# Condition step in 64-row tiles on pairs of batches, with work moved from VectorE to GpSimd and ScalarE and new orders on all engines

## What was changed

The condition step works on pairs of batches: each group of 128 rows is taken as two row halves, each with its own 64-column block, so one 128x128 fp32 matmul becomes four of 64x64x64 that write two banks. The bias matmul becomes two of 256 columns. The low parts of the key, query and value weights, the key bias and the condition's bias rows are made on GpSimd; the casts of the mask, the Hadamard matrix and the identity on ScalarE. The key weights come ahead of the query weights as places in the ring, the second half of x is loaded by the queue of the weights, behind the first three batches, and four filler matmuls are left of seven. The PSUM plan and the orders of TensorE, ScalarE, VectorE and GpSimd are new.

```diff
-W_Q, W_K, W_V, W_OUT, W_GU = 0, 1, 2, 3, 4
+W_K, W_Q, W_V, W_OUT, W_GU = 0, 1, 2, 3, 4
...
-KEEP_WARM = 7
+KEEP_WARM = 4
...
-        cond_blk = prob[1][:, 0:2].rearrange("p i r k -> p (i r k)").rearrange("p (g j d) -> p g j d", j=SLOTS, d=T)
+        cond_blk = prob[1][:, 0:1].rearrange("p i r k -> p (i r k)").rearrange("p (g f d) -> p g f d", f=2, d=T)
...
-        banks = [ctx.enter_context(nc.psum_tensor(f"bank{i}", [P, HT], F32)) for i in range(8)]
+        all_banks = ctx.enter_context(nc.psum_tensor("bank", [P, 8, HT], F32))
+        banks = [all_banks[:, i, :] for i in range(8)]
...
-            if n <= W_V:
-                eng.wait_ge(w_lo_first, n + 1)
-            else:
-                eng.wait_ge(w_lo_made, n - W_V)
+            eng.wait_ge(w_lo_made, n + 1)
...
+        def conditioned_tiles(s, c):
+
+            return [("xc", 0, c), ("xd", 0, c)] if s == 0 else [("xc", 1, 0), ("xc", 1, 1)]
+
+        def conditioned_part(s, c):
+
+            low, high = (TILES[name][0] for name in conditioned_tiles(s, c))
+            at = s * c * (HT // 2)
+            pair = all_banks[:, low:high + 1:high - low, at:at + HT // 2]
+            return pair.rearrange("p h (g k) -> p g h k", g=GROUPS)
+
+        def by_slot_pair(ap):
+            return ap.rearrange("p (g h k) -> p g h k", g=GROUPS, h=2)
 
...
             for n in range(STAGES):
                 load_weights(n)
+            sp.dma_start(x_slot[1], x_slots[:, GROUPS:2 * GROUPS, :]).then_inc(x_loaded[1], 16)
...
             def conditioned(s, c):
-                ps = claim("xc", s, c)
                 pe.wait_ge(blk_made, s + 1)
                 pe.wait_ge(x_loaded[s], 16)
+                for name, half_, m in conditioned_tiles(s, c):
+                    if s == 0 or c == 0:
+                        claim(name, half_, m)
                 for g in range(GROUPS):
-                    pe.matmul(ps[:, g * P:(g + 1) * P], x_slot[s][:, g, c * P:(c + 1) * P],
-                              cond_blk[:, s * GROUPS + g], start=(g == 0), stop=False, skip_group_check=True)
+                    for u in range(2):
+                        for h in range(2):
+                            ps = tile(*conditioned_tiles(s, c)[h])
+                            rows_, at = slice(64 * h, 64 * h + 64), (s * c * GROUPS + g) * 2 * T
+                            pe.matmul(ps[64 * u:64 * u + 64, at:at + 2 * T],
+                                      x_slot[s][rows_, g, c * P + 64 * u:c * P + 64 * u + 64],
+                                      cond_blk[rows_, s * GROUPS + g], start=(s * c == 0 and g == 0), stop=False,
+                                      skip_group_check=True)
 
             def conditioned_bias(s, c):
                 pe.wait_ge(ones_made, 1)
                 pe.wait_ge(fbias_made, s + 1)
-                full(pe.matmul(tile("xc", s, c)[:, :], ones[:, :], fbias[:, s * BH:(s + 1) * BH, :], start=False,
-                               stop=True, skip_group_check=True), "xc", s, c)
+                of_half = fbias[:, s * BH:(s + 1) * BH, :].rearrange("n (g h j) d -> n h g (j d)", g=GROUPS, h=2)
+                for h, name in enumerate(conditioned_tiles(s, c)):
+                    ps = tile(*name)[:, s * c * (HT // 2):(s * c + 1) * (HT // 2)]
+                    last = pe.matmul(ps, ones[:, :], of_half[:, h], start=False, stop=True, skip_group_check=True)
+                    if s == 0 or c == 1:
+                        full(last, *name)
+
+            def wait_conditioned(s, c):
+                wait_read(pe, "xc" if s else "xd", s, c)
 
             def projected(name, n, s, m):
                 w = weights(n)
                 ps = claim(name, s, m)
                 for c in range(DC):
-                    wait_read(pe, "xc", s, c)
+                    wait_conditioned(s, c)
                     last = both([ps], unit(w, m * DC + c), rows(act_hi, act_lo, c, [s]), c == 0, c == DC - 1)
...
             key(0, 0)
             query(0, 0)
+            conditioned(1, 0)
+            conditioned(1, 1)
+            conditioned_bias(1, 0)
+            conditioned_bias(1, 1)
             key(0, 1)
-            conditioned(1, 0)
             scores(0, 0)
-            conditioned_bias(1, 0)
-            conditioned(1, 1)
-            conditioned_bias(1, 1)
+            key(1, 0)
             query(0, 1)
-            key(1, 0)
+            key(1, 1)
             scores(0, 1)
             query(1, 0)
             v(0, 0)
-            key(1, 1)
+            scores(1, 0)
             v(0, 1)
-            scores(1, 0)
-            values(0, 0)
             query(1, 1)
             v(1, 0)
+            values(0, 0)
+            v(1, 1)
             values(0, 1)
             scores(1, 1)
             project(0, 0, 0, 1)
             project(0, 1, 0)
             project(0, 1, 1)
-            v(1, 1)
...
-            for s in range(HALVES):
-                act.dma_start(x_slot[s], x_slots[:, s * GROUPS:(s + 1) * GROUPS, :]).then_inc(x_loaded[s], 16)
+            act.dma_start(x_slot[0], x_slots[:, 0:GROUPS, :]).then_inc(x_loaded[0], 16)
+
+            def constants():
+                act.wait_ge(matrix_loaded, 16)
+                act.activation(had[:, :], matrix[:, 0:P], ACT.Copy).then_inc(had_made, 1)
+                act.wait_ge(ident_summed, 1)
+                act.activation(ident_bf[:, :].rearrange("p (a r) -> p a r", r=T), ident_rows[:, :].unsqueeze(1)
+                               .to_broadcast([P, SLOTS, T]), ACT.Copy).then_inc(ident_made, 1)
+
+            act.wait_ge(const_loaded, 16)
+            act.activation(causal_bf[:, :, :], const[:, C_CAUSAL:C_CAUSAL + T].unsqueeze(1)
+                           .to_broadcast([P, 16, T]), ACT.Copy).then_inc(causal_made, 1)
 
             def split_weights(n):
...
             def conditioned_hi(s, c):
-                wait_full(act, "xc", s, c)
-                act.activation(act_hi[:, c, half(s)], tile("xc", s, c)[:, :], ACT.Copy).then_inc(xc_hi_made, 1)
+                for name in conditioned_tiles(s, c):
+                    wait_full(act, *name)
+                done = act.activation(by_slot_pair(act_hi[:, c, half(s)]), conditioned_part(s, c), ACT.Copy)
+                if s == 0:
+                    free(done, "xc", s, c)
+                else:
+                    done.then_inc(xc_hi_made, 1)
 
...
-            split_weights(W_Q)
             split_weights(W_K)
             conditioned_hi(0, 0)
+            conditioned_hi(0, 1)
+            split_weights(W_Q)
             split_weights(W_V)
-            conditioned_hi(0, 1)
             keys(0, 0, 0, 1)
+            queries(0, 0)
+            constants()
             split_weights(W_OUT)
-            queries(0, 0)
-            keys(0, 1, 0, 1)
-            split_weights(W_GU)
             conditioned_hi(1, 0)
             conditioned_hi(1, 1)
+            split_weights(W_GU)
+            keys(0, 1, 0, 1)
+            exps(0, 0)
+            keys(1, 0, 0, 1)
             queries(0, 1)
-            exps(0, 0, 1)
-            keys(1, 0, 0, 1, 2, 3)
+            keys(1, 0, 2, 3)
+            exps(0, 1)
             spread_slots(0, 0)
+            queries(1, 0)
...
             dve.wait_ge(index_loaded, 16)
-            dve.tensor_copy(index_f[:, :], index_i[:, :]).then_inc(setup, 1)
             dve.wait_ge(const_loaded, 16)
-            dve.wait_ge(setup, 1)
-            dve.tensor_tensor(onehot_slot[:, :, :], idx_slot.unsqueeze(2).to_broadcast([P, NG, N]),
+            dve.tensor_tensor(onehot_slot[:, :, :], index_i[:, 0:NG].unsqueeze(2).to_broadcast([P, NG, N]),
                               const[:, C_NROW:C_NROW + N].unsqueeze(1).to_broadcast([P, NG, N]),
                               ALU.is_equal).then_inc(setup, 1)
+            dve.tensor_copy(idx_row, index_i[:, NG:NG + B]).then_inc(setup, 1)
 
             def condition_product(s):
-                dve.wait_ge(setup, 2)
+                dve.wait_ge(setup, 1)
                 dve.tensor_tensor(cond_prod[s], cond_all.unsqueeze(1).to_broadcast([P, GROUPS, T, N]),
                                   onehot_slot[:, s * GROUPS:(s + 1) * GROUPS, :].unsqueeze(2)
                                   .to_broadcast([P, GROUPS, T, N]), ALU.mult).then_inc(prod_cond, 1)
 
...
                 dve.wait_ge(sel_made, s + 1)
                 dve.tensor_tensor(cond_blk[:, g], cond_sel[:, g].unsqueeze(2)
-                                  .to_broadcast([P, GROUPS, SLOTS, T]),
-                                  const[:, C_SLOT:C_SLOT + SLOTS].unsqueeze(1).unsqueeze(3)
-                                  .to_broadcast([P, GROUPS, SLOTS, T]), ALU.mult).then_inc(blk_made, 1)
-
-            def condition_bias(s):
-                b = slice(s * BH, (s + 1) * BH)
...
+                if s == 0:
+                    wait_read(dve, "xc", s, c)
+                else:
+                    dve.wait_ge(xc_hi_made, DC)
+                free(dve.tensor_tensor(by_slot_pair(act_lo[:, c, half(s)]), conditioned_part(s, c),
```

(215 more changed lines are left out.)

7 lines of the change are left out of this document (removed), and 23 rows, old and new, of the table EARLY_BANKS.

## The computation

```python
# x (32, 32, 256); itok (32,) in 0..7; fside (8, 32)
def cond(x, subjects, weights, bias):          # per batch: one of 8 matrices 32x32, over the time axis
    out = einsum('bct,bcd->bdt', x, weights[subjects])
    return out + bias[subjects][:, :, None]
def attn(x):                                   # 16 heads of 16, causal, scale 1/16
    q, k, v = split(x @ W_qkv + b_qkv)
    return softmax(mask(q k^T / 16)) v @ W_out + b_out
def cond2(x):                                  # LoRA linears, one adapter (rank 16) per batch, I = 1024
    h = silu(lora(x, Wg, Ag, Bg)) * lora(x, Wu, Au, Bu)
    return lora(h, Wd, Ad, Bd)
def ffn(x):
    return einsum('bsh,dh->bsd', fwht(silu(x @ W1.T) * (x @ W3.T)), W2)
x = x + attn(cond(x, itok, cond_weights, fside))
x = x + ffn(cond2(x))
```

## Baseline

| what | value |
|---|---|
| profiled execution | 214.37 us, span 212.6 us |
| TensorE busy (matmuls) | 206.2 us, 97% |
| VectorE, ScalarE, GpSimd busy | 96.7, 93.1, 104.9 us |
| granted TensorE clock | 0.999 |
| chain that ended last | TensorE 88%, VectorE 3%, DMA 3%, ScalarE 3%, issue 1% |
| low part of a weight batch on GpSimd | 21 of 128x512, mean 1294 ns |

### Profiler output for the unedited kernel

The page is one execution under the profiler, slowest core; times in us unless marked ns, Lnnn a source line. Parts: engine busy times, 40 slices in busy tenths (PEclk is TensorE's granted clock), DMA queues, the critical chain, the costliest instruction groups (busy, mean ns, idle before and its releaser), DMA issues.

```text
span 212.6 us, 5689 instructions
## 1 busy us (share of the span) xinstructions
PE 206.2 (97%) x2265; PEld 164.8 (78%) x2265; DVE 96.7 (45%) x175; ACT 93.1 (44%) x162; POOL 104.9 (49%) x120
## 2 busy tenths in 40 slices
PE   7799999899999999999999999999999999999994
PEld 3467788588777878787888788788888888888894
DVE  3799998897557973020220300067922222220211
ACT  2356889585957042351450460324666664420000
POOL 4005788269656340827643458002599999440000
PEclk9999999999999999999999999999999999999999
DMA  5950056726430362041210451201011000000211
GB/s 152 393 209 3 5 143 159 208 57 173 116 90 15 91 189 74 0 114 24 62 29 23 122 233 33 69 0 33 19 49 54 0 0 0 0 3 0 99 49 49
DMA packets 16265, 16.68 MB, mean 78 GB/s; under 512 B 1776, under 2 KB 13040, under 8 KB 15984
## 3 DMA queue, kind: packets, MB, share of 16 engines
q1 hardware_dynamic: 15808, 15.26, 23.5%
q10 hardware_dynamic: 432, 1.07, 1.6%
HBM read 15.27 MB, written 1.05 MB: 77 GB/s over the span
## 4 chain that ended last, share of the span: by engine, by line
PE 88%; DVE 3%; DMA 3%; ACT 3%; issue 1%; SPq 0%; ACTq 0%
PE bank L484 25%; PE bank L486 23%; PE bank L488 23%; PE bank L641 8%; DMA raw<-w_stream 3%; PE bank L681 2%; DVE aux_lo L1144 1%; PE bank L558 1%; PE bank L584 1%; ACT k_x L843 1%; PE bank L613 1%; PE bank L503 1%; ACT aux_hi L878 1%; PE bank L539 1%; PE bank L538 1%
## 5 line engine op out<-in xcount | busy, mean ns | idle before, releaser
L1391 POOL TENSOR_TENSOR h_lo<-tmp_b,h_hi 128x512 fp32r<-128x512 f32 x32 | 42.6, 1353 | 40.7 <-ACT h_hi L892 40.7
L484 PE MATMUL bank<-act_hi,w_hi 128*128 128x512 f32 x144 | 52.7, 402 | 0.1
L486 PE MATMUL bank<-act_lo,w_hi 128*128 128x512 f32 x144 | 51.1, 391 | 0.0
L488 PE MATMUL bank<-act_hi,w_lo 128*128 128x512 f32 x144 | 50.9, 389 | 0.0
L1214 DVE TENSOR_TENSOR tmp_b<-bank,tmp_a 128x512 f32<-128x512 f32 x32 | 20.7, 684 | 61.7 <-ACT tmp_a L899 35.7
L1344 POOL TENSOR_TENSOR w_lo<-raw,w_hi 128x512 fp32r<-128x512 f32 x21 | 27.0, 1294 | 20.2 <-ACT w_hi L827 20.2
L484 PEld LDWEIGHTS bank<-act_hi,w_hi 128*128 128x128 f32 x144 | 27.0, 188 | 8.1 <-issue 1.9
L899 ACT ACTIVATE tmp_a<-bank 128x512 f32<-128x512 f32 x32 | 17.3, 592 | 33.0 <-PE bank L641 28.8
L488 PEld LDWEIGHTS bank<-act_hi,w_lo 128*128 128x128 f32 x144 | 27.0, 188 | 5.9
L486 PEld LDWEIGHTS bank<-act_lo,w_hi 128*128 128x128 f32 x144 | 27.0, 188 | 5.1
L892 ACT ACTIVATE h_hi<-tmp_b 128x512 fp32r<-128x512 f32 x32 | 19.7, 632 | 19.9 <-DVE tmp_b L1214 19.9
(11 more groups left out here) (98 smaller groups left out, 252.0 us busy)
## 6 DMA issues: line engine op xcount, KB each, us to landing
raw<-w_stream SPq DMA_DIRECT2D x24, 256.0 KB, 3.5
b_own<-w_stream SPq DMA_DIRECT2D x32, 128.0 KB, 3.0
k_x<-x_slots ACTq DMA_DIRECT2D x2, 512.0 KB, 6.7
resid<-x_feat SPq DMA_DIRECT2D x1, 1024.0 KB, 8.1
tmp_a<-w_t SPq DMA_DIRECT2D x1, 1024.0 KB, 4.8
out_feat<-tmp_b SPq DMA_DIRECT2D x3, 256.0 KB, 2.1
a_down_raw<-w_stream SPq DMA_DIRECT2D x1, 512.0 KB, 3.9
b_down<-w_stream SPq DMA_DIRECT2D x32, 16.0 KB, 2.0
```

What stands on the lines that cost most here:

```text
L484: pe.matmul(ps[:, :], w[0], x_hi, start=start, stop=False)
L486: pe.matmul(ps[:, :], w[0], x_lo, start=False, stop=False)
L488: last.append(pe.matmul(ps[:, :], w[1], x_hi, start=False, stop=stop))
L1391: pool.tensor_tensor(lo, tmp_b[:, n % 4, :], f32(hi), ALU.subtract).then_inc(prod_split, 1)
```

## On the chip

New time over old: 0.9937, so faster.

The changed kernel takes 212.98 us (212.89 to 213.00, four runs) against 214.31 us for the kernel before in the same session: a ratio of 0.9937, with a 95% interval of 0.9922 to 0.9951. That is 1.3 us faster, about half of the 2.5 us that were forecast. The span of the profiled execution falls from 212.6 to 211.1 us, and the granted clock is 1.000.

The account below looks back on a forecast made before the run. The prediction took TensorE to bound the kernel: 1.8 us from the earlier start, less 0.3 us for the query low part, plus 1.0 us of saved condition steps, gave 2.5 us, thus 214.1 - 2.5 = 211.6 us, range 209.4 to 213.9 us.

Parts of the forecast that it names:

- TensorE bounds the kernel, so the first projection's start counts: Kernel start: first projection at about 10.3 us instead of 12.09 us, 1.8 us earlier, with TensorE almost without a gap afterwards.
- The query weights' low part may give 0.3 us back: Early projections: GpSimd needs about 1.3 us for this low part against 0.68 us, which may cost 0.3 us of the earlier start.
- Two steps behind the first projection save 1.0 us: Two of four condition steps, behind the first projection: 1.1 us saved, less about 0.1 us for split bias matmuls.
- The new orders later: I count these as equal: Later stretch: VectorE loses about 4 us of work, so the 0.8 us wait may shrink; new orders may add one; net zero.
- The way to a slower kernel: GpSimd late with query low part and softmax normalisation: TensorE waits some 4 us more, about 215.6 us; chance of slower 0.11.

## Afterwards

### Why the gain was half of the forecast

**The main cause.** The kernel gets faster because the condition step runs in 64x64 tiles. Two steps take 1.09 us where one did. With the old condition step (its blocks, matmuls and bias) put back into the changed kernel, and all else kept, it took 214.98 us, 2.0 us more than the 212.98 us of the full change and 0.2% (0.1 to 0.3%) more than the kernel before, run beside it. So the rest of the change has no gain of its own: without the tiles it costs 0.2%. The gain is smaller than forecast mainly because the new orders make the stretch from the first scores to the first gate matmul 0.9 us longer (25.40 against 24.54 us), and because the start is held up by 0.7 us in place of 0.3 us.

**Direction and range: right.** The time was forecast as 211.6 us with a range of 209.4 to 213.9 us, and faster with a chance of 0.76. It is 212.98 us. The forecast gain of 2.5 us is nearly twice the measured 1.3 us.

**"TensorE bounds the kernel, so the first projection's start counts": right with a discount.** The start was forecast at 10.3 us and is at 10.29 us. With eight more filler matmuls, which put it back by 1.67 us, the kernel took 214.13 us, so the early start is worth 1.15 us and not its full length. Two reasons given for it were wrong. The first blocks were to take VectorE less time, being half as large. They took 0.87 us against about 0.68 us before, and the condition step itself began at 7.49 us instead of 7.25 us. And half of x out of the way was to bring the first weights earlier. Their split does begin at 7.61 us instead of 8.34 us, but in three traces with the same loads, the same steps and the same four fillers it began at 6.72, 6.72 and 7.83 us, and the first projection started at 10.33, 10.25 and 10.26 us all the same. What moved the start is TensorE's own row of work: two steps of about 0.5 us less, and four fillers instead of seven. With the old step put back it starts at 11.40 us. It could move because the low part that the first projection needs is now the first that is made, done at 9.71 us, and no longer the second, behind a condition product on VectorE (12.03 us before).

**"The query weights' low part may give 0.3 us back": mis-sized, 0.7 us in all.** The first twelve projection matmuls took 3.60 us against 2.86 us. The wait for that low part on GpSimd (1.29 us, done at 12.25 us) is 0.37 us, and the first matmul behind it takes 0.1 us more than the others. The rest is small: the key's six matmuls took 1.65 instead of 1.50 us, and the step to the 64-row tiles behind them 0.09 us. The second blocks on VectorE took long next to GpSimd (0.99 us) but were done at 13.54 us, 0.26 us before TensorE had time for them. With the low part back on VectorE the wait for it was gone, but the kernel took 212.82 us, a difference within the intervals.

**"Two steps behind the first projection save 1.0 us": right.** The lead grows from 1.80 to 2.00 us while the held-up projections cost 0.74 us, so the saved work is 2.00 - 1.80 + 0.74 = 0.94 us.

**"The new orders later: I count these as equal": wrong, and this is the step that failed.** From 20 to 45 us the lead falls from 2.00 to 1.14 us, and 0.34 us of it come back later, a net loss of 0.5 us. The profile before showed one wait of 0.8 us there and TensorE otherwise full, which I took for slack. It was not: TensorE was full because the order put value projections and scores where it would have waited. Beside it runs a chain of VectorE, ScalarE and GpSimd (normalise, spread, heads, high and low parts, residual).

The loss does not depend on how early TensorE comes. The stretch from the first scores to the first gate matmul takes 24.54 us in the kernel before, and under the new orders 25.40 us with the full lead, 25.48 us with the start put back by twelve fillers, and 25.46 us with the old condition step, where TensorE has no lead. So the saved TensorE work does move the chain; it is the new orders that make the chain longer. The second low part of the attention output is done 21.94 us after the stretch begins (18.65 to 40.59 us) against 20.39 us before (20.65 to 41.04 us). The chain's part behind the softmax begins later: the first product with the values starts 14.59 us after the stretch begins (at 33.24 us) against 11.48 us (at 32.13 us), behind more projections, and the GpSimd product that it needs is done at 32.27 us in place of 30.51 us.

Part of this is paid back by what TensorE does meanwhile, the last value projection above all, 1.44 us of work done ahead. Then nothing is left to fill the wait for the residual: the first gate matmul starts 1.39 us after the adapter matmuls in place of 1.04 us. Putting this projection back behind the output projection did not help. It took 213.98 us, 1.0 us more, with VectorE's starts unchanged. Holding GpSimd's normalisation back, so that it no longer ran beside VectorE's low part, cut the stretch to 24.92 us and the kernel to 212.50 us. Which of the new orders, TensorE's or another engine's, sets the chain's later start stays open: no run separates them.

With the measured sizes (start, held-up projections, saved steps, new orders) the sum is 1.8 - 0.7 + 0.9 - 0.5 = 1.5 us. It is the lead at 136 us, from which the sizes were taken, and the span of the traces fell by as much; the medians differ by 1.3 us.

**The way to a slower kernel**, GpSimd late with the query low part and the normalisation and about 4 us of waits, was the right mechanism at a small part of the size: about 0.5 us at the start, and 0.45 us at the output projection, which starts its second step at 40.28 instead of 40.73 us once the normalisation is held back. VectorE's low part there was held up in the kernel before too (1.82 us), so this second piece is no cost of the change.

What stays open is where the 0.3 us come from that are won back between 72 and 136 us, and what the new load of x does by itself.

### What to carry to other kernels

A TensorE that is busy without a gap may still hang on a chain of the other engines, with other work put in as filler. So don't count new orders as equal because the engine looks full: follow the chain from a start on TensorE to the next result that TensorE needs, and compare its length before and after (20.39 and 21.94 us here). To tell an order's cost from that of a changed lead, measure the same stretch in kernels that come to it at different times; here it stayed at 25.40 to 25.48 us. When a step moves from VectorE to GpSimd, count it twice: its own longer time (1.29 us against 0.68 us for a weight's low part), and what it does to those VectorE instructions beside it that read two SBUF operands. And an experiment that undoes a change must have the old instruction shapes: sixteen 64-column passes cost 1.92 us where eight of 128 columns cost 1.09 us.

### What the runs showed of the hardware

VectorE slows down beside GpSimd when both of its inputs lie in SBUF. The low part of the attention output took 1.58 us with GpSimd normalising, and 0.75 us once GpSimd was held back, with nothing else changed. The 256-column blocks took 0.87 and 0.99 us beside GpSimd's bias rows, and the second ones took 0.42 us in the kernel where GpSimd ran small copies instead. A subtraction that reads PSUM and SBUF took its usual 0.69 us from 9.35 us on, although GpSimd was at work until 9.71 us. The Trainium skill, "GPSIMD Engine Reference", Specifications, says that the SBUF interfaces are shared with VectorE, with contention for VectorE instructions in a two-port mode or with two SBUF inputs. By that rule the trace agrees in all three cases, and the blocks, which I had costed by their size alone, should have been costed beside GpSimd. The delay goes the other way as well: GpSimd's first low part took 1.33 us when it started at 8.38 us, but 2.07 us in the kernel with twelve fillers, where it started at 7.58 us beside a VectorE product of two SBUF operands that ran from 7.30 to 8.51 us.

Four 64x64 tiles run side by side for fp32 passes of 64 columns: 64 passes in 1.09 us, 17 ns each, against 136 ns for a pass of 128 rows and 128 columns. A quarter of the array and half the columns would give 136 / 8 = 17 ns, so there was no overhead to see. The Trainium skill, "TensorEngine Tiling (Array Packing)", The Solution, describes 64x64 as four independent tiles; the trace agrees.
